# Twelve DMA issues per graph moved from SP's queue to ScalarE's in the edge stage of a four-layer graph network

## What was changed

The twelve DMAs of u's parts are issued by ACT: those of this graph's half 1 behind ACT's unit 0, those of the next graph's half 0 behind its unit 12. SP keeps the mask, v's parts and the loads of x. SP's waits on bcast in flatten are gone; ACT has itself waited for the unit that frees the half.

```diff
--- before.py
+++ after.py
@@ -252,16 +252,6 @@
                             sp.dma_start(still[row:row + 8, p, half, 12 * a:12 * a + 12, :],
                                          vparts[:, p, s, a * P:a * P + P]).then_inc(still_in[p], 16)
 
-            def flatten(g, p, a):
-
-                at_least(sp, bcast, UNITS * (g - 1) + 12 * (a + 1))
-                for half in range(2):
-                    for s in range(3):
-                        row = U_ROW[half] + s
-                        at = a * P + half * HALF
-                        sp.dma_start(moving[row:row + 1, half, a].rearrange("o l b j -> o (l b) j"),
-                                     uparts[:, p, s, at:at + HALF]).then_inc(u_in[a], 16)
-
             load(0, 0)
             load(1, 1)
             sp.wait_ge(set_, 3)
@@ -275,19 +265,15 @@
             load(2, 0)
             sp.wait_ge(set_, SETUP)
             stationary(0, 0)
-            flatten(0, 0, 0)
-            flatten(0, 0, 1)
 
             def body(i):
                 for p in range(2):
                     g = 2 * i + p
                     if ahead(g, 1):
                         stationary(g + 1, 1 - p)
-                        flatten(g + 1, 1 - p, 0)
                         if ahead(g, 3):
                             sp.wait_ge(uv_ps, projected(g, "uv"))
                             load(g + 3, 1 - p)
-                        flatten(g + 1, 1 - p, 1)
             pair_loop(sp, body)
 
         @block.gpsimd
@@ -381,6 +367,15 @@
                 act.wait_ge(reduced, UNITS * (g + 1))
                 act.copy(sums[:, 8 * LOW:HID].rearrange("p h s -> p (h s)"), red[:, 32 * LOW:4 * HID]).then_inc(high_taken, 1)
 
+            def flatten(p, a):
+
+                for half in range(2):
+                    for s in range(3):
+                        row = U_ROW[half] + s
+                        at = a * P + half * HALF
+                        act.dma_start(moving[row:row + 1, half, a].rearrange("o l b j -> o (l b) j"),
+                                      uparts[:, p, s, at:at + HALF]).then_inc(u_in[a], 16)
+
             for n, (g, k) in enumerate(((0, "uT"), (0, "vT"), (1, "uT"), (1, "vT"), (0, "uv"))):
                 act.wait_ge(uv_ps, n + 1)
                 if n == 2:
@@ -388,6 +383,8 @@
                 if n == 3:
                     act.wait_ge(pool, split_v(0))
                 spread(g, g, k, n % RING)
+            act.wait_ge(set_, SETUP + 2)
+            flatten(0, 0)
 
             def body(i):
                 for p in range(2):
@@ -409,6 +406,12 @@
                             n = g * UNITS + e - CMPS + 1
                             at_least(act, reduced, n)
                             act.activation(cmps[:, e % CMPS].rearrange("p l (h j) -> p h l j", h=2), bank[:, s % RING], ACT.Sign).then_inc(signed, 1)
+                        if e == 0:
+
+                            flatten(p, 1)
+                        if e == 12 and ahead(g, 1):
+                            act.wait_ge(pool, split_u(g + 1))
+                            flatten(1 - p, 0)
                         if e == TAKE_HIGH_AT and not (known(g) and g == 0):
                             take_high(g - 1)
                         if e == TAKE_LOW_AT:
```

## The program it belongs to

```python
mask = (adj > 0.0).astype(x.dtype)
W1a, W1b = (W1[:F], W1[F:])                       # HID = 192
xj_proj = x @ W1a
diff = x[:, :, None, :] - x[:, None, :, :]
h = relu(xj_proj[:, :, None, :] + diff @ W1b + b1)
hm = einsum('bjkh,bjk->bjh', h, mask)
return hm @ W2 + deg[..., None] * b2
```

## Where the time went without the edit

| | |
|---|---|
| median of 3 runs | 4757.35 us (4728.78 to 4770.49) |
| profiled execution, its span | 4754.56 us, 4752.8 us |
| busy over the span: PE, DVE, ACT, POOL | 72%, 72%, 48%, 21% |
| Sign ops of ACT from 700 to 1600 us | 457, 468.3 us busy, 283.4 us idle before them for PE |
| PE waits for DMA home<-uparts from 400 to 1680 us | 114.2 us in 27 waits, longest 4.6 us |
| mean granted TensorE clock from 300 to 1650 us | 0.80 |

### Its profile

One profiled execution on the slowest core, in us unless ns is written; L12 is line 12 of the kernel. 1 busy time (PEld: TensorE's weight loads), 2 busy tenths in 40 slices (PEclk: granted clock), 3 DMA queues, 4 the chain that ended last, 5 costly groups with the idle time before them and its releaser, 6 DMA issues. The chain is left out here.

```text
span 4752.8 us, 114863 instructions
## 1 busy us (share of the span) xinstructions
PE 3430.1 (72%) x37506; PEld 2208.9 (46%) x37856; DVE 3401.7 (72%) x7643; ACT 2296.2 (48%) x3362; POOL 1016.0 (21%) x1509
## 2 busy tenths in 40 slices
PE   0058899898998897530018888888888888888564
PEld 0035555555555555330005555555555555555432
DVE  8846656566666662479988888888888888887434
ACT  0035656565565661000006666666666666666111
POOL 0045555455555542120010000000000000000100
PEclk9997878687787875555559999999999999999576
DMA  1022222222222221000000000000000000000000
GB/s 62 14 48 54 53 53 53 52 53 55 52 53 54 54 54 54 1 0 0 0 1 4 2 2 2 2 2 2 2 2 2 2 2 2 2 2 3 4 0 18
DMA packets 399680, 104.96 MB, mean 22 GB/s; under 512 B 392913, under 2 KB 397842, under 8 KB 398866
## 3 DMA queue, kind: packets, MB, share of 16 engines
q1 hardware_dynamic: 399474, 102.99, 10.2%
HBM read 17.79 MB, written 2.10 MB: 4 GB/s over the span
## 5 line engine op out<-in xcount | busy, mean ns | idle before, releaser
L1046 ACT CAST q_copies<-q_cnt 128x768 bf16<-128x768 f32 x1408 | 1106.6, 798 | 567.7 <-PE q_cnt L1167 508.9
L459 DVE TENSOR_SCALAR cmps<-bank 128x1024 bf16<-128x1024 f32 x768 | 927.5, 1223 | 595.6 <-PE bank L535 589.2
L535 PE MATMUL bank<-home,still 91*128 91x512 bf16 (+1 forms) x3072 | 1086.0, 452 | 155.6 <-DMA home<-uparts 146.9
L411 ACT ACTIVATE cmps<-bank 128x1024 bf16<-128x1024 f32 x768 | 787.1, 1025 | 489.1 <-PE bank L535 484.4
L1163 PE MATMUL q_cnt<-q_base,ones 128*128 128x384 bf16 x2816 | 704.7, 332 | 142.6 <-ACT q_copies L1046 107.7
L490 PEld LDWEIGHTS red<-one_v,cmps 128*128 128x128 bf16 x12288 | 581.3, 102 | 443.3 <-issue 223.0
L1081 DVE TENSOR_TENSOR q_above<-q_srow,q_xg 128x512 bf16<-128x512 f32 x1024 | 697.7, 681 | 85.1 <-issue 76.5
L1167 PE MATMUL q_cnt<-q_nv,q_above 128*128 128x384 bf16 x2816 | 697.2, 330 | 0.0
L1180 PEld LDWEIGHTS q_aggp<-q_gap,q_clips 128*128 128x128 bf16 x12288 | 585.2, 97 | 188.1 <-issue 7.6
L1180 PE MATMUL q_aggp<-q_gap,q_clips 128*128 128x3 bf16 x12288 | 595.7, 165 | 0.5 <-DVE q_clips L1105 0.5
L490 PE MATMUL red<-one_v,cmps 128*128 128x4 bf16 x12288 | 550.4, 167 | 0.6 <-DVE cmps L459 0.4
(11 more groups left out here) (260 smaller groups left out, 3554.9 us busy)
## 6 DMA issues: line engine op xcount, KB each, us to landing
still<-away SPq DMA_DIRECT2D x128, 384.0 KB
still<-vparts SPq DMA_DIRECT2D x768, 24.0 KB
home<-uparts SPq DMA_DIRECT2D x768, 12.0 KB, 2.0
q_rows<-Sparts SPq DMA_DIRECT2D x768, 4.0 KB, 1.6
home<-in_adjT SPq DMA_DIRECT2D x2, 4096.0 KB, 16.5
adjc<-in_adj SPq DMA_DIRECT2D x8, 512.0 KB, 3.4
xTg<-in_xT SPq DMA_DIRECT2D x64, 32.0 KB, 2.0
home<-in_x SPq DMA_DIRECT2D x1, 2048.0 KB, 9.5
```

What stands on the lines that cost most here:

```text
L411: act.activation(cmps[:, e % CMPS].rearrange("p l (h j) -> p h l j", h=2), bank[:, s % RING], ACT.Sign).then_inc(signed, 1)
L459: dve.tensor_scalar(cmps[:, e % CMPS].rearrange("p l (h j) -> p h l j", h=2), bank[:, s % RING], 0.0, None, ALU.is_gt).then_inc(compared, 1)
L535: last = pe.matmul(bank[:, s % RING, half], still[0:DEPTH[half], p, half, e], moving[0:DEPTH[half], half, a, :, b], start=True, stop=True)
L1046: act.copy(copies[:, n % COPIES].rearrange("p c s i -> p c (s i)"), cnt[:, n % 2, :, 0:3 * P]).then_inc(taken, 1)
```

## Expected

SP's queue was taken to limit every other graph before, ACT's bursts to stall TensorE after. 25.0 us plus 2 x 2.05 us gave 29.1 us a graph, 5.4 us more, times 64 = +345 us: about 5100 us, range 4660 to 5260.

## On the chip

The edit cost 11.6% of the run time.

The changed kernel took 5305.43 us (median of 4 runs, 5288.24 to 5311.82) against 4754.19 us before: a ratio of 1.116, 95% interval 1.110 to 1.122. That is 551 us more, or 8.6 us for each of 64 graphs. The profiled execution took 5311.82 us, with a span of 5310.0 us.

A forecast was written before the change was run, and what follows sets the result against it.

The forecast's parts named there:

- SP's queue as the limit before, and the end of its wait: Edge stage: SP's queue limits every other graph; twelve issues removed free 7.5 us, so the 4.4 us TensorE wait goes.
- ACT held by its issues as SP is: ACT's order in the edge stage: two added bursts of six issues, each holding ACT some 3.77 us.
- The pace without waits: Edge stage: a graph without waits estimated at 17.6 us at full clock and 28.6 us at half clock.
- The stall behind a burst: Unit behind each ACT burst comes 2.5 us late at full clock, 1.6 us at half; 2 x 2.05 us a graph.
- the ring took up part of ACT's delay: Three PSUM buffers between TensorE and ACT: forecast said they can't cover a delay of 2.5 or 1.6 us.
- The clock, taken at two thirds of the work at half: Edge stage: with two thirds of the work at half clock, a graph takes 25.0 us before stalls.
- The mechanism: TensorE's stalls behind ACT's bursts: many of the four shorter stalls in two graphs expected to drop the clock too.
- The way to a gain that was named: Edge stage: 2.5 us stalls leave the clock full; 22.6 us a graph, about 4687 us; chance of faster 0.27.

## Looking back

### Why the direction was right and the size too small

The main cause of the measured 5305 us: six DMA issues in a row keep ACT from its next unit for 3.75 us behind its unit 12, and for 6.4 us (median; 6.76 us in the graph at 1004 us) behind its unit 0, where they run beside the mask's transfers; the ring of three PSUM buffers is full by then, TensorE has nowhere to write and idles, and during that idle time or shortly after it the granted clock falls from full to half. Copies of the same length put on ACT in the kernel before, with all DMAs left on SP, gave 5325 us; the same twelve issues on ACT, one or two at a time, gave 4468 us. Against that kernel the two holds cost 837 us; the 551 us measured are what is left of them after the gain on SP's queue.

- SP's queue as the limit before, and the end of its wait: right. TensorE's waits for u's parts, 75.6 us in the 900 us looked at before, are gone after. With the holds taken away as well a graph takes 18.8 us instead of 23.7.
- ACT held by its issues as SP is: right for the burst behind unit 12. Six took 3.75 us on ACT's queue and 3.77 us on SP's.
- The pace without waits, estimated at 17.6 us a graph at the full clock and 28.6 us at the half clock: a little low. With the issues one or two at a time the clock stayed at 1.00 and TensorE was busy 18.0 us a graph; at the half clock the changed kernel kept it busy 29.3 us a graph.
- The stall behind a burst, given as 2 x 2.05 = 4.1 us a graph: this term failed. TensorE was idle 5.5 us a graph. Behind unit 12 the stall was 2.3 us where the burst began at the full clock (2.5 forecast), 0.8 to 1.4 us where it began at the half clock (1.6 forecast) and 1.5 us in the mean: there the ring took up part of ACT's delay, which the forecast had ruled out. Behind unit 0 it was 4.1 us in the mean and up to 5.7 us, twice the forecast, because that burst was priced from a quiet moment at 3.77 us and took 6.4 us. It starts 1.0 us after the two mask transfers of 384 KB each. With those cut to 16 KB it took 4.3 us (median), and with the burst put behind unit 6 it took 4.2 us and the kernel 5105 us. The Trainium skill's page "DMA: Bandwidth & Descriptors", section "Issuing engines are not separate DMA queues", says that DMAs started by different engines run on the same 16 DMA engines and interleave. The trace agrees: the median time from issue to landing was 3.5 us in the burst at 1004 us, beside the mask's transfers, and 2.0 us in the one behind unit 12 (3.8 and 2.0 us over 700 to 1600 us).
- The clock, taken at two thirds of the work at half: this term was too small as well. TensorE was busy 26.6 us a graph where the forecast had 25.0. Of the unit matmuls from 700 to 1600 us 999 of 1340, or 75%, started at the half clock; with the forecast's own two paces that gives 25.8 us, and the other 0.8 us comes from the paces, which were both slower than estimated. The mechanism was right: in the idle stretch of 2.29 us that began at 1024.1 us, behind unit 12, the clock went from 1.00 to 0.50, and there were 34 such falls in 28 graphs. The two thirds were stated without a working, so that they came near is luck. The Trainium skill's page "TensorE: Matmul & The Clock Gate", section "HAM oscillation — how this bites in real kernels", tells of a kernel whose waits between bursts of matmuls put the clock back to half each time. The trace agrees in kind: here ACT's holds, not DMA waits, stand between the matmuls.
- Together: 1.4 us of stall and 1.6 us of clock a graph, times 64, are 192 us; 5100 + 192 = 5292 us, against 5305 measured. The range ended at 5260 us and missed for these two terms.
- The way to a gain that was named, stalls that leave the clock full, did not come for bursts of six. It did come with the issues one or two at a time, where no stall passed 0.6 us and the clock stayed at 1.00.

Two things stay open: what lengthens a burst by the last 0.4 to 0.7 us when the mask's transfers are small or past (both times SP was issuing v's parts beside it), and what makes the clock rise again after some graphs sooner than after others.

### What to carry to other kernels

In this kernel, DMA issues moved to a compute engine cost next to nothing where one or two stood behind an op and most were shorter than it, and stopped the engine when six stood in a row: here twelve a graph in two bursts made the kernel 12% slower, and spread over the engine's units 6% faster, the gain on SP's queue included. Before placing a burst, compare its length with what the buffers between the engines can bridge, and look at which other transfers start at that moment; take the burst's price from there and not from a quiet stretch. Where the stalled chain ends in TensorE, price the stall twice, once as idle time and once as the work done at half clock behind it.

### What the runs showed of the hardware

- A DMA issue on ACT overlaps the op started before it: Sign at 1004.45 us for 1.02 us, first issue at 1004.46 us. The op behind waits for the whole burst.
- Six issues of 12 KB took 3.75 us with the DMA engines 6% busy (1020 to 1024 us) and 6.76 us beside two transfers of 384 KB, with them 78% busy (1004.45 to 1007.45 us): the issuing engine was held longer when the DMA engines were busy.
- The clock fell in idle stretches of 2.29 and 2.43 us, both shorter than the 4.37 us stretch of the kernel before, and stayed at 1.00 through one of 0.35 us. Counted over 700 to 1600 us, the changed kernel had 34 idle stretches over 0.3 us that began at the full clock: 19 saw the fall before they ended, the other 15 (0.79 to 2.29 us long) within 2.5 us after. Stretches of the same 2.29 us stand on both sides. With the issues one or two at a time, 45 stretches of up to 0.60 us brought no fall from 700 to 1400 us.
